# A layered state-space scan on one NeuronCore: the stores of y are issued by ScalarE's queue at the end of the period of their copies, in place of SyncE's queue one period later

## The chip, the core and the metric

The kernel runs on one core of a Trainium2 chip. The metric is the device time of one launch in microseconds (us). The engines are TensorE (PE in the profile, its weight loads PEld), VectorE (DVE), ScalarE (ACT), GpSimd (POOL) and SyncE (SP), which here only issues DMAs. Each engine runs its own instructions in the order in which they are written and waits on semaphores; an engine that issues a DMA does so in that same order.

## The reference

Three state-space layers over 64 sequences of 750 steps with 64 channels and 64 states, halved in length between layers, then a GRU and a mixture of experts:

```python
def _ssm_layer(x, A_log, Dp, W_dbc, W_dt, b_dt):
    A = -jnp.exp(A_log)
    dbc = jnp.einsum('ble,ce->blc', x, W_dbc)
    delta, Bm, Cm = jnp.split(dbc, [DT_RANK, DT_RANK + N_STATE], axis=-1)
    delta = jax.nn.softplus(jnp.einsum('blr,er->ble', delta, W_dt) + b_dt)
    dA = jnp.exp(delta[..., None] * A)
    dBx = (delta * x)[..., None] * Bm[:, :, None, :]
    def combine(c1, c2):
        a1, h1 = c1
        a2, h2 = c2
        return (a1 * a2, h1 * a2 + h2)
    _, hs = jax.lax.associative_scan(combine, (dA, dBx), axis=1)
    y = jnp.einsum('blen,bln->ble', hs, Cm)
    return y + Dp * x
...
for i in range(NUM_LAYERS):
    x = _ssm_layer(x, A_log[i], D[i], W_dbc[i], W_dt[i], b_dt[i])
    if i < NUM_LAYERS - 1:
        b, l, d = x.shape
        x = x[:, :l // 2 * 2].reshape(b, l // 2, 2, d).mean(axis=2)
```

The change touches only the scan (`ssm`). The tail (norms, GRU, experts) follows it.

## The kernel before

The scan goes through the sequence in chunks of T = 5 time steps for all 64 sequences: 150 chunks in layer 0, 75 in layer 1, 38 in layer 2, 263 in all. Each engine has a `period(p, ...)`, and in period p it works on several chunks at once:

- GpSimd (L341) multiplies the state of chunk p by its decay, in 10 half steps (two halves of the states for each time step); VectorE (L398) adds the new input to each half step, and, in every second one, first scales it in PSUM (L394). A half step needs the one two before it.
- ScalarE makes the decays of chunk p+1: 24 Exp instructions (L511), each from a bank psD that TensorE filled with delta times A (L602, `delta_broadcast`). TensorE may be two banks ahead. GpSimd starts chunk p+1 when all 24 are done. Between the Exps ScalarE has other work: Copy of C into cz (L471, step 1), the steps of softplus for chunk p+2 (L479 to L484 at step 3, the Ln L488 at step 4), two bf16 limbs (L499, L503), and four copies of y of chunk p-1 from psC to ysb (`evac`, L519, steps 5, 10, 15, 21). In layers 1 and 2 the first thing in a period is a Copy of xin with the factor 0.5 (L453), in layer 2 another into xq.
- TensorE has before the broadcast of step 0 a group of products (L544) for half step 1, which waits for VectorE's sums of the period before.
- VectorE adds relu to the Ln (L420, between half steps 2 and 3), which waits for L488, and makes the limbs of chunk p+2; the last one is L432.
- SyncE's queue issues all DMAs. In period p: five stores of y of chunk p-2 (`store_y`, L269), loads of the next x (`load_x` in layer 0, L198; `load_y` in layers 1 and 2, L216 and L217: four loads of y and two of x), `limbs_in` for chunk p+1 (ub, ua, rdx: 11 loads), `store_x` (L229), and `limbs_out` for chunk p+2: it waits for L432 and writes the limbs to DRAM (L236 to L238), then reads them back as rows (L243), which TensorE needs for its broadcasts of the next period.

`load_y` first waits for s_xs, VectorE's xin of the same period (L413), since it writes the buffers that L413 reads. Of ysb there is one buffer: the first copy of chunk c (`evac`, g == 0) waits until the stores of chunk c-1 have landed (s_y).

`plan` lays out single periods at the ends of a layer and loops of six periods between them: 24 iterations in layer 0, 11 in layer 1, 5 in layer 2. A loop turns back 23, 10 and 4 times. All engines run the same plan.

Names used below: "the last Exp" is the 24th of a period; "a turn" is a jump back to the head of a loop.

Of the kernel before, what the change touches and what calls it, by code (L numbers as in the profile page):

```python
# [10 lines left out]
HALF = 64  # L11
PAIRS = 32
T = 5
# [3 lines left out]
FIRST = [0, CHUNKS[0], CHUNKS[0] + CHUNKS[1]]  # L17
# [9 lines left out]
YG = 4  # L27
# [9 lines left out]
def layer_of(g):  # L37
    return 2 if g >= FIRST[2] else 1 if g >= FIRST[1] else 0


def ssm(nc, io):

    ctx = ExitStack()
    with ctx:
        def sb(name, shape, dt=FP32):
            return ctx.enter_context(nc.sbuf_tensor(name, shape, dt))
# [4 lines left out]
        def sem(name):  # L51
            return ctx.enter_context(nc.semaphore(name))

        xT, Alog, Dp, Wbd, Wdt, bdt, sel_d, id_d = (io[k] for k in ("xT", "Alog", "D", "Wbd", "Wdt", "bdt", "sel", "ident"))
        y_dram = [nc.dram_tensor(f"y{i}", [CHUNKS[i] * T, PAIRS, 128], FP32, kind="Internal").ap() for i in range(2)]
# [24 lines left out]
        ysb = sb("ysb", [128, YG, T * HALF])  # L80
# [25 lines left out]
        S = {n: sem(n) for n in (  # L106
            "s_const s_w0 s_w1 s_ea s_at s_as s_az s_ai s_al s_wb s_xq s_ud s_ux s_rdx0 s_rdx1 s_bt s_m s_dt s_q0 s_q1 s_q2 s_ua s_xt0 s_xt1 s_xt2 s_yl s_xp s_tr s_xo s_xs s_xin s_x1s s_zb s_za s_rz s_zl s_dl s_dd s_p0 "
            "s_r1 s_p1 s_p2 s_us s_row00 s_row01 s_row02 s_row10 s_row11 s_row12 s_um0 s_um1 s_cp s_cz s_db s_exp s_dxb s_u s_h s_c s_ev s_y").split()}
# [46 lines left out]
        def snap(eng, v):  # L155

            return v if isinstance(v, int) else eng.snap(v)
# [14 lines left out]
        def _(sp):  # L172
# [9 lines left out]
            def expand_A(l):  # L182
                for c in LIMB9:
                    for b in range(2):
                        at0 = (8 * c + 4 * b) * HALF * 128 + 64 * b
                        dst = alz[l, at0:at0 + 4 * 80 * 128].rearrange("(q r n) -> q r n", q=4, n=128)[:, 0:16, 0:HALF]
                        sp.dma_start(dst, as3[:, l, c // 3, :]).then_inc(S["s_ai"], 16)

            def limbs_of_A(l):
                sp.wait_ge(S["s_ai"], 18 * 16 * (3 if l else 1))  # L190
                sp.dma_start(al[:].rearrange("p e n -> p (e n)"), alz[l].rearrange("(p x) -> p x", p=128)).then_inc(S["s_al"], 16)

            def load_x(c, c0, k):

                at_c, used, used2 = snap(sp, c), snap(sp, c - 2), snap(sp, c * 2 - 4)
                wait(sp, S["s_cp"], used, c0 - 2)
                wait(sp, S["s_dd"], used2, 2 * (c0 - 2))
                sp.dma_start(xin[k][:], xT[bass.ds(at_c, 1), :, :].rearrange("c p n -> (c p) n")).then_inc(s_xt[k], 16)  # L198

            def load_y(c, c0, l):  # L200

                n, n0 = c - FIRST[l], c0 - FIRST[l]
                chunks = min(2, CHUNKS[l - 1] - 2 * n0)
                at_x = [snap(sp, n * 2 + v) for v in range(chunks)]
                at_t = [snap(sp, (n * 2 + v) * T) for v in range(chunks)]
                stored = snap(sp, (n * 2 + (FIRST[l - 1] + chunks)) * 80)
                x_stored = snap(sp, (n * 2 + chunks) * 16)
                used = snap(sp, c - FIRST[1])

                wait(sp, S["s_xs"], used, c0 - FIRST[1])  # L210
                sp.wait_ge(S["s_y"], stored)
                if l == 2:
                    sp.wait_ge(S["s_x1s"], x_stored)
                for v in range(chunks):
                    for a in range(2):
                        sp.dma_start(yld[:, 2 * a + v, :], y_dram[l - 1][bass.ds(at_t[v], T), 16 * a:16 * a + 16, :]).then_inc(S["s_yl"], 16)  # L216
                    sp.dma_start(xprev[:, :, v, :], x_dram[l - 1][bass.ds(at_x[v], 1), :, :].rearrange("c p (a x) -> (c p) a x", a=8)).then_inc(S["s_xp"], 16)  # L217
# [29 lines left out]
            def limbs_in(c, c0):  # L247

                k, free, there = c0 % 2, snap(sp, c * SLOTS - SLOTS), snap(sp, c * 16 + 16)
                wait(sp, S["s_dxb"], free, (c0 - 1) * SLOTS)  # L250
                sp.wait_ge(S["s_us"], there)
                for b in range(2):
                    src = ubd[k].rearrange("l x (b n) g -> b (l x) (n g)", b=2)[b].unsqueeze(0).broadcast_to([3, 12, HALF * T * 4])
                    sp.dma_start(ub[k][b:72:2, b, :, :], src).then_inc(s_um[k], 16)
                sp.wait_ge(S["s_ua"], there)
                for x in range(4):
                    for b in range(2):
                        src = uad[k, b, :, x].rearrange("l g e -> l (g e)").unsqueeze(1).broadcast_to([3, 3, HALF * T * 4])
                        sp.dma_start(ua[k][2 * x + b:72:8, x, :, :], src).then_inc(s_um[k], 16)
                sp.wait_ge(S["s_ux"], there)  # L260
                sp.dma_start(rdx[k][0:24, :, :], ux[k].rearrange("l (r e) x -> (l r) (e x)", e=16)).then_inc(s_rdx[k], 16)

            def store_y(c, c0, l):

                at_t, there = [snap(sp, (c - FIRST[l]) * T + t) for t in range(T)], snap(sp, c * YG + YG)
                sp.wait_ge(S["s_ev"], there)
                for t in range(T):
                    dst = y_dram[l][bass.ds(at_t[t], 1), :, :]
                    sp.dma_start(dst.rearrange("t (g j h) (b e) -> (t j h b) g e", j=4, h=2, b=2),  # L269
                                 ysb[t:128:8, :, t * HALF:(t + 1) * HALF]).then_inc(S["s_y"], 16)  # L270

            def period(p, k, ls, p0):

                if p0 == -3:
                    sp.wait_ge(S["s_w0"], 1)
                    for l in range(3):
                        sp.dma_start(alz[l].rearrange("(p x) -> p x", p=128), al[:].rearrange("p e n -> p (e n)")).then_inc(S["s_az"], 16)
                    load_x(0, 0, 0)
                    sp.wait_ge(S["s_as"], 5)
                    sp.wait_ge(S["s_az"], 48)  # L280
                    expand_A(0)
                    limbs_of_A(0)
                    sp.wait_ge(S["s_w0"], ZEROED)
                    sp.wait_ge(S["s_w1"], 4)
                if p0 + 1 in FIRST[1:]:
                    sp.wait_ge(S["s_exp"], (p0 + 1) * STEPS)
                    limbs_of_A(layer_of(p0 + 1))
                if p0 + 2 in FIRST[1:]:
                    l = layer_of(p0 + 2)
                    sp.wait_ge(S["s_zb"], p0 + 2)  # L290
                    sp.dma_start(wbd[:, 0:2, :], Wbd[:, 3 * l:3 * l + 2, :]).then_inc(S["s_wb"], 16)
                    if l == 2:
                        sp.dma_start(wbd[:, 2:3, :], Wbd[:, 8:9, :]).then_inc(S["s_wb"], 16)
                if 2 <= p0:
                    store_y(p - 2, p0 - 2, layer_of(p0 - 2))
                c, c0 = p + 2, p0 + 2
                l = ls[3]
                if ls[4] == 0 and p0 > -3:
                    load_x(p + 3, p0 + 3, (p0 + 3) % 3)
                if ls[4]:  # L300
                    load_y(p + 3, p0 + 3, ls[4])
                if ls[2] is not None:
                    limbs_in(p + 1, p0 + 1)
                if l is not None and l > 0:
                    store_x(c, c0, l)
                if l is not None:
                    limbs_out(c, c0)
                if p0 == 0:
                    expand_A(1)
                    expand_A(2)  # L310

            run(sp, period)
            sp.wait_ge(S["s_y"], 80 * TOTAL)
            sp.wait_ge(S["s_x1s"], 16 * (CHUNKS[1] + CHUNKS[2]))
# [123 lines left out]
        def _(act):  # L438
# [5 lines left out]
            def period(p, k, ls, p0):  # L444
                c, c0, l2 = p + 2, p0 + 2, ls[3]
# [4 lines left out]
                for i, (q, j, ne) in enumerate(GROUPS):  # L450
# [12 lines left out]
                    if i == CZ_STEP and ls[1] is not None:  # L463
# [5 lines left out]
                        for b in range(2):  # L469
                            h = slice(b * 64, b * 64 + 64)  # L470
# [37 lines left out]
                    if ls[2] is not None:  # L508
                        act.wait_ge(S["s_db"], (p + 1) * STEPS + (i + 1))
                        e0 = 16 * q + j  # L510
                        nc.scalar.activation(hb[ke][:, :, :, :, e0:e0 + ne].rearrange("p a t x e -> p (a t x) e"),  # L511
                                             psD[i % 2][:, 0:ne * COLS].rearrange("p (e c) -> p c e", e=ne),
                                             ACT.Exp).then_inc(S["s_exp"], 1)

            def evac(c, c0, g):
                act.wait_ge(S["s_c"], c * YG + (g + 1))
# [726 lines left out]
```

## Time and profile before

| | |
|---|---|
| median of 3 runs | 7409.08 us (7395.01 to 7424.6) |
| profiled execution, its own time | 7387.87 us |
| its span | 7386.1 us |
| GpSimd busy | 6179.8 us (84% of the span) |
| VectorE busy | 5901.6 us (80%) |
| TensorE busy | 5818.7 us (79%), granted clock 0.893 |
| ScalarE busy | 4773.4 us (65%) |
| q1, all DMAs of the program | 395.12 MB, 23.6% of 16 engines |

Busy times are sums over the whole span; GpSimd does nearly nothing in the last 15% of it, the tail, so its share within the scan is higher than 84%. Instructions that issue DMAs, wait or branch are not counted as busy, so SyncE has no busy time here, and its queue is read in the timeline. In the timeline a row is one or several instructions of a group: start, duration from the first to the last of them, engine, line, what is written and read, and in square brackets the idle time before with what ended it.

### The profile page before, as it was taken

The page shows a single profiled execution, that of the slowest core. Times are in us where ns is not written, and L with a number is a line of the kernel's source. Part 1 is how long each engine was busy: PE and PEld are TensorE (multiplying, and loading weights), DVE is VectorE, ACT ScalarE, POOL GpSimd, SP SyncE. Part 2 cuts the span into 40 slices and gives each one's busy share as a digit, 9 for nine tenths or more (in the row PEclk, how much of TensorE's full clock was granted, in tenths as well). Part 3 has the DMA queues.
Part 4 walks back from the last instruction along what each step waited for, and adds up shares of the span by engine and source line. Part 5 has one row for each costly group of instructions (what it writes and reads, how often), then busy time and mean ns, then how long its engine had stood idle before and what let it go on. Part 6 is the DMA issues. An engine that isn't in the chain of part 4 may idle for free. (4 is left out here: it accounts for less than half of the span.)

```text
span 7386.1 us, 167923 instructions
## 1 busy us (share of the span) xinstructions
PE 5818.7 (79%) x49385; PEld 3493.5 (47%) x49385; DVE 5901.6 (80%) x7664; ACT 4773.4 (65%) x11190; POOL 6179.8 (84%) x2677
## 2 busy tenths in 40 slices
PE   5887777877778777777777787777778778768879
PEld 3444444444444444444444444444444444436645
DVE  5888888888888888888888888888888888755578
ACT  5767766776777677677666676676667667533322
POOL 6999999999999999999999999999999999900000
PEclk9999999999999999999999998999999988965569
DMA  3222222222222222222333333333333333210000
GB/s 92 55 55 54 55 56 54 55 55 56 54 54 55 56 56 54 55 56 56 73 66 66 66 66 66 66 66 66 67 79 67 67 65 66 50 38 0 0 3 15
DMA packets 1411686, 406.21 MB, mean 55 GB/s; under 512 B 1220833, under 2 KB 1346804, under 8 KB 1410053
## 3 DMA queue, kind: packets, MB, share of 16 engines
q1 hardware_dynamic: 1410821, 395.12, 23.6%
q8 instruction: 488, 8.00, 0.5%
q14 instruction: 377, 3.09, 0.1%
HBM read 273.38 MB, written 121.48 MB: 53 GB/s over the span
## 5 line engine op out<-in xcount | busy, mean ns | idle before, releaser
L341 POOL TENSOR_TENSOR h<-h 128x1024 f32<-128x1024 f32 x2624 | 6126.1, 2379 | 249.9 <-DVE h L398 211.7
L511 ACT ACTIVATE h<-psD 128x480 f32<-128x480 f32 (+1 forms) x6312 | 3483.5, 592 | 1513.9 <-PE psD L602 1433.5
L398 DVE TENSOR_TENSOR h<-h,psX 128x1024 f32<-128x1024 f32 x2630 | 3200.0, 1220 | 1033.5 <-POOL h L341 689.8
L602 PE MATMUL psD<-row,al 128*128 128x160 bf16 x16832 | 2011.2, 243 | 758.2 <-ACT h L511 609.8
L602 PEld LDWEIGHTS psD<-row,al 128*128 128x128 bf16 x16832 | 1324.4, 101 | 1406.7 <-ACT h L511 1108.2
L614 PE MATMUL psC<-h,cz 128*32 128x320 f32 x16832 | 1659.6, 468 | 6.8 <-DVE h L398 4.0
L394 DVE TENSOR_TENSOR psX<-psX,bt 128x1024 f32<-128x1024 f32 x1315 | 1610.1, 1224 | 17.5 <-PE psX L544 16.7
L544 PE MATMUL psX<-rdx,sel 128*128 128x256 bf16 x5260 | 866.4, 288 | 541.8 <-DVE h L398 393.3
L544 PEld LDWEIGHTS psX<-rdx,sel 128*128 128x128 bf16 x5260 | 416.5, 99 | 1222.6 <-issue 759.3
L541 PE MATMUL psX<-ua,ub 128*128 128x256 bf16 x5260 | 874.7, 290 | 43.7 <-DVE h L398 30.6
L541 PEld LDWEIGHTS psX<-ua,ub 128*128 128x128 bf16 x5260 | 597.9, 151 | 495.7 <-issue 240.5
L519 ACT ACTIVATE ysb<-psC 128x320 f32<-128x320 f32 x1052 | 461.5, 439 | 61.3 <-PE psC L614 26.7
L819 POOL TENSOR_TENSOR hT<-hx,hT 128x352 f32 (+1 forms) x17 | 15.8, 929 | 575.8 <-ACT hx L1027 575.8
L614 PEld LDWEIGHTS psC<-h,cz 128*32 128x32 f32 x16832 | 339.6, 110 | 307.7 <-issue 46.2
L826 POOL TENSOR_TENSOR hcp<-hT,xnT 128x512 f32 (+1 forms) x12 | 15.3, 1274 | 274.1 <-PE bank L1155 260.7
L453 ACT ACTIVATE xin<-xin 128x160 f32<-128x160 f32 x113 | 38.0, 336 | 302.4 <-DVE xin L413 249.3
L887 DVE SCALAR_TENSOR_TENSOR un<-bank,bn,rt 64x64 f32<-64x64 f32 x187 | 54.4, 291 | 177.7 <-PE bank L1118 152.8
L571 PE MATMUL psS<-xin,wbd 128*128 128x160 f32 x526 | 165.8, 407 | 27.6 <-DMA xin<-xT_in 24.4
L479 ACT ACTIVATE zt<-psS,bd,wdt 128x160 f32<-128x160 f32 x263 | 127.5, 485 | 86.4 <-PE psS L572 84.7
L560 PE MATMUL psS<-xin,wbd 128*128 128x160 f32 x526 | 180.1, 438 | 3.8 <-DVE xin L413 2.6
L471 ACT ACTIVATE cz<-psS 64x160 f32<-64x160 f32 x526 | 172.2, 327 | 15.0 <-PE psS L560 3.5
L1117 PE MATMUL bank<-zn,whh 128*128 128x64 f32 x374 | 123.0, 432 | 70.9 <-DVE zn L895 70.9
(132 smaller groups left out, 4329.5 us busy)
## 6 DMA issues: line engine op xcount, KB each, us to landing
ub<-ubd SPq DMA_DIRECT2D x526, 90.0 KB
ua<-uad SPq DMA_DIRECT2D x2104, 22.5 KB
row<-ud SPq DMA_DIRECT2D x263, 157.5 KB
row<-ud SPq DMA_DIRECT2D x263, 135.0 KB
ud<-d SPq DMA_DIRECT2D x526, 60.0 KB, 1.9
y<-ysb SPq DMA_DIRECT2D x1315, 16.0 KB, 2.5
yld<-y SPq DMA_DIRECT2D x450, 40.0 KB
row<-ud SPq DMA_DIRECT2D x263, 67.5 KB
```

The source lines that it names most:

```text
L341: nc.gpsimd.tensor_tensor(now, now, before, ALU.mult).then_inc(S["s_u"], 1)
L394: nc.vector.tensor_tensor(spread, spread, b_t, ALU.mult).then_inc(S["s_m"], 1)
L398: nc.vector.tensor_tensor(now, now, new, ALU.add).then_inc(S["s_h"], 1)
L471: nc.scalar.activation(cz[kc][h, :, 0:3:2, 8 * b:8 * b + T].rearrange("p (x a) h t -> p x a h t", a=2), psS[h, zone].rearrange("p (x t a h ...
L511: nc.scalar.activation(hb[ke][:, :, :, :, e0:e0 + ne].rearrange("p a t x e -> p (a t x) e"), psD[i % 2][:, 0:ne * COLS].rearrange("p (e c) ...
L519: nc.scalar.activation(ysb[:, g, :], psC[:, 0:T * HALF], ACT.Copy).then_inc(S["s_ev"], 1)
L541: last = nc.tensor.matmul(out, ub[k][:, :, :, g].rearrange("p b n -> p (b n)"), ua[k][:, :, g, :], start=True, stop=True)
L544: last = nc.tensor.matmul(psX[:, s % 2, j // 2, 256 * (j % 2):256 * (j % 2) + 256], sel[:, j, :], one, start=True, stop=True)
L560: nc.tensor.matmul(psS[:, zone], wbd[:, C_ + ls[1] % 2, :], xin[k][:], start=True, stop=True).then_inc(S["s_cp"], 1)
L571: nc.tensor.matmul(psS[:, zone], wbd[:, Z, :], xin[kx][:], start=True, stop=True)
L602: last = nc.tensor.matmul(psD[i % 2][:, v * COLS:(v + 1) * COLS], al[:, 16 * q + j + v, :], row[k][:, j + v, :], start=True, stop=True)
L614: last = nc.tensor.matmul(psC[32 * j:32 * j + 32, 0:T * HALF], czv[:, 4 * g + j, 16 * h:16 * h + 32], hb[k][:, 2 * g + j // 2, :, 2 * (j % ...
```

## The change

`store_y` is removed from SyncE's program. ScalarE gets the same function, with the same five DMAs, the same addresses and the same semaphore s_y, and calls it at the end of its `period(p, ...)` for chunk p-1, whose four copies it made in that period. Before, SyncE issued the stores of chunk p-1 near the head of period p+1. The waits on s_y (in `evac`, `load_y` and at SyncE's end) are as before.

```diff
@@ SyncE
-            def store_y(c, c0, l):
-
-                at_t, there = [snap(sp, (c - FIRST[l]) * T + t) for t in range(T)], snap(sp, c * YG + YG)
-                sp.wait_ge(S["s_ev"], there)
-                for t in range(T):
-                    dst = y_dram[l][bass.ds(at_t[t], 1), :, :]
-                    sp.dma_start(dst.rearrange("t (g j h) (b e) -> (t j h b) g e", j=4, h=2, b=2),
-                                 ysb[t:128:8, :, t * HALF:(t + 1) * HALF]).then_inc(S["s_y"], 16)
...
-                if 2 <= p0:
-                    store_y(p - 2, p0 - 2, layer_of(p0 - 2))
@@ ScalarE, end of period()
+
+                if ls[0] is not None:
+                    store_y(p - 1, p0 - 1, ls[0])
+
+            def store_y(c, c0, l):
+
+                at_t = [snap(act, (c - FIRST[l]) * T + t) for t in range(T)]
+                act.wait_ge(S["s_ev"], c * YG + YG)
+                for t in range(T):
+                    dst = y_dram[l][bass.ds(at_t[t], 1), :, :]
+                    act.dma_start(dst.rearrange("t (g j h) (b e) -> (t j h b) g e", j=4, h=2, b=2),
+                                  ysb[t:128:8, :, t * HALF:(t + 1) * HALF]).then_inc(S["s_y"], 16)
```

On ScalarE, the end of period 1 and the first instructions of layer 0's loop (period 2), before the change. ysb is the buffer of y, h the state with its decays, psC and psD banks of PSUM:

```order
L519 ACTIVATE ysb<-psC 128x320
L511 ACTIVATE h<-psD 128x160x2 x3
L145 UNCONDITIONAL_BRANCH
L145 ISA
L153 ISA
```

and with it:

```order
L520 ACTIVATE ysb<-psC 128x320
L500 ACTIVATE h<-psD 128x160x2 x3
L513 DMA y<-ysb 16x4x64 x5
L145 UNCONDITIONAL_BRANCH
L145 ISA
L153 ISA
```

The five stores stand between the last Exp and whatever ScalarE does next; at the end of a loop's sixth period this is the branch. On SyncE, from the end of one period (uad) into the next, where layer 1's loads begin (yld, xprev), before:

```order
L245 DMA uad<-u 80x6x64
L269 DMA y<-ysb 16x4x64 x5
L216 DMA yld<-y 80x1x128 x2
L217 DMA xprev<-xT_in 128x8x20
L216 DMA yld<-y 80x1x128 x2
```

and with the change:

```order
L245 DMA uad<-u 80x6x64
L216 DMA yld<-y 80x1x128 x2
L217 DMA xprev<-xT_in 128x8x20
L216 DMA yld<-y 80x1x128 x2
```

The stores are gone from there; everything behind them in SyncE's period keeps its order.

## Rows read from the trace of the kernel before

**Rows 1.** Busy time by stretch: length, then each engine's busy time (instructions), clock, DMA.
```profile
300.00:3500.00 3200.00, 2542.05 (x23541) 1492.83 (x23537) 2650.34 (x2961) 2255.08 (x5247) 3137.42 (x1346) 0.94 0.24 55
3800.00:5400.00 1600.00, 1259.28 (x11523) 738.52 (x11522) 1327.09 (x1607) 1103.89 (x2577) 1500.21 (x643) 0.92 0.31 66
5600.00:6300.00 700.00, 561.01 (x5040) 331.39 (x5037) 580.72 (x703) 492.67 (x1152) 656.23 (x282) 0.90 0.31 66
```
**Rows 2.** Waits of SyncE's queue: 300 to 3500, then 3800 to 5500 (total, times, longest).
```profile
SPq L236 <- DVE d L432: 623.3, 135, 5.2
...
SPq L236 <- DVE d L432: 8.9, 11, 1.5
```
**Rows 3.** Timeline of a period of layer 1 (start, us, engine, line, operation, count).
```profile
4220.32 3.96 SPq L269 DMA_DIRECT2D y<-ysb  x5
...
4220.62 0.34 ACT L453 ACTIVATE xin<-xin 128x160 f32<-128x160 f32 x1 [2.30 <-DVE xin L413]
...
4222.36 0.58 PE L602 MATMUL psD<-row,al 128*128 128x160 bf16 x3 [2.03 <-DMA row<-ud]
4222.73 0.82 PE L560 MATMUL psS<-xin,wbd 128*128 128x160 f32 x2
...
4224.65 1.91 SPq L216 DMA_DIRECT2D yld<-y  x2
...
4229.03 2.39 POOL L341 TENSOR_TENSOR h<-h 128x1024 f32<-128x1024 f32 x1 [1.25 <-DVE h L398]
...
4232.33 2.37 POOL L341 TENSOR_TENSOR h<-h 128x1024 f32<-128x1024 f32 x1 [0.92 <-DVE h L398]
```
**Rows 4.** Waits, 3800 to 6400 us: TensorE's for rows.
```profile
PE psD L602 <- DMA row<-ud: 76.0, 57, 3.0
```
**Rows 5.** Timeline at the head of a period of layer 0.
```profile
3002.64 3.77 SPq L269 DMA_DIRECT2D y<-ysb  x5
...
3003.47 9.35 POOL L341 TENSOR_TENSOR h<-h 128x1024 f32<-128x1024 f32 x4 [0.34 <-ACT h L511]
...
3005.33 0.48 PE L560 MATMUL psS<-xin,wbd 128*128 128x160 f32 x2
...
3005.53 0.57 ACT L511 ACTIVATE h<-psD 128x480 f32<-128x480 f32 x1 [2.23 <-PE psD L602]
...
3009.18 0.32 ACT L488 ACTIVATE psS<-zt 128x160 f32<-128x160 f32 x1
...
3011.73 0.33 DVE L420 TENSOR_TENSOR psS<-psS,rz 128x160 f32<-128x160 f32 x1
```
**Rows 6.** All stores of y: duration in ns (min/median/max), and time to landing.
```profile
L269 SPq DMA_DIRECT2D y<-ysb x1315: 553/567/1963, 122.2 to 6461.2; - x188
...
DMA to landing us min/median/max: 1.8/2.5/9.4
```
**Rows 7.** Timeline of a period of layer 0 with a longer hole on ScalarE.
```profile
1052.85 0.57 ACT L511 ACTIVATE h<-psD 128x480 f32<-128x480 f32 x1 [3.35 <-PE psD L602]
...
1061.95 2.37 POOL L341 TENSOR_TENSOR h<-h 128x1024 f32<-128x1024 f32 x1 [0.48 <-DVE h L398]
```
**Rows 8.** Timeline at a turn of layer 0's loop: ScalarE, then GpSimd.
```profile
1268.50 0.58 ACT L511 ACTIVATE h<-psD 128x480 f32<-128x480 f32 x1 [4.86 <-PE psD L602]
...
1274.24 2.38 POOL L341 TENSOR_TENSOR h<-h 128x1024 f32<-128x1024 f32 x1 [0.97 <-DVE h L398]
1277.67 11.72 POOL L341 TENSOR_TENSOR h<-h 128x1024 f32<-128x1024 f32 x5 [1.05 <-DVE h L398]
```
**Rows 9.** Timeline at a turn of layer 1's loop: ScalarE.
```profile
4296.08 0.34 ACT L453 ACTIVATE xin<-xin 128x160 f32<-128x160 f32 x1 [5.27 <-issue]
4299.22 0.57 ACT L511 ACTIVATE h<-psD 128x480 f32<-128x480 f32 x1 [2.81 <-PE psD L602]
```
**Rows 10.** Waits of the whole span: ended by issue, ScalarE's and TensorE's.
```profile
PE psX L544 <- issue: 136.9, 37, 4.7
...
ACT xin L453 <- issue: 53.1, 11, 5.8
```

## The prediction

> **What bounds the kernel now.** I read the views from coarse to fine. First the busy time by stretch [rows 1]: in every stretch of the scan GpSimd has the largest sum, 3137.42 of 3200 us while layer 0 runs. One GpSimd product with its share of idle time takes 3200 / 1346 = 2.377 us in layer 0, 1600 / 643 = 2.488 in layer 1 and 700 / 282 = 2.482 in layer 2. Ten of them make a period, so a period of layers 1 and 2 is 1.1 us longer than one of layer 0, with the same GpSimd work. A gain can only be idle time of GpSimd: about 0.5 us a period in layer 0 (2.0% of 23.8), about 1.5 in the later ones (6.2% of 24.9). A loss has to reach GpSimd too.
>
> Next, who waits on SyncE's queue [rows 2]. In layer 0 the queue waits 623.3 us for VectorE's third limb (L432) over some 134 periods, 4.6 us a period: it has time to spare. In layer 1 that wait is 8.9 us in 64 periods: the queue is full and comes late to the limbs. The period at 4220 [rows 3] shows what follows: SyncE, done late with the row loads, spends 3.96 us on the five stores, and TensorE stands 2.03 us for the row before it can make the first broadcast of the next period; GpSimd loses 1.25 + 0.92 = 2.17 us. There are 57 such waits in the two later layers, 76.0 us [rows 4].
>
> Then ScalarE. It makes the decays of chunk p+1 in period p, and GpSimd's first product of the next period starts right behind its last Exp (3003.47, 0.34 us idle) [rows 5]. After that last Exp ScalarE stands 2.23 us until TensorE has the first broadcast, since TensorE waits for VectorE's last sum of the old period. That hole is where the five stores now go.
>
> **The change part by part.** *ScalarE's issue time.* SyncE needs 3.77 us for five stores [rows 5], 0.567 us median for one issue and the rest for registers [rows 6]. No trace shows ScalarE issuing. I take the same 3.8 us, because the descriptors are the same. From below it could be 5 x 0.553 = 2.8 us (the shortest issue, no registers), from above 5 x 1.963 = 9.8 us (the longest); the nearest row is SyncE's five in a row. ScalarE's own wait, for its last copy three Exps back, is free. The issue can begin as soon as the last Exp (0.45 us) is handed over, so I let it end 3.6 us behind that Exp. Everything of ScalarE's next period queues behind it: the first Exp (in layer 1 the Copy of xin), then cz, |z|, Ln; TensorE waits for these, then VectorE and GpSimd.
>
> What lies beside other work: 2.23 of the 3.6 us fills the hole; the first Exp starts 1.4 us later than at 3005.53. The first thing that VectorE wants from ScalarE is the Ln of L488, done at 9.50 and used at 11.73 (L420) [rows 5]: 2.23 us of slack against 1.4 of delay, so such a period costs nothing. Further down ScalarE has idle time to catch up (its busy time is 2255.08 / 134.6 = 16.8 us of 23.8, plus 3.8 is 20.6) [rows 1]. In periods where the hole is already 3.35 us the Ln is just in time and GpSimd already loses 0.48 [rows 7]; there the delay is 3.6 - 3.35 = 0.25 us, and all of it is lost. In layers 1 and 2 a Copy of xin comes first (2.30 us of hole) and takes some 0.3 us of the slack. I charge 0.25 us in three quarters of about 220 ordinary periods: **+40 us**. Bounds: 0, if all is hidden; and, if a late ScalarE costs what a late row costs (hole 3.35 us: 0.48 lost [rows 7]; a hole of 4.6, from 4220.62 - 2.30 to 4222.36 + 0.58: 2.17 lost [rows 3]; a slope of 1.3), 0.48 + 0.25 x 1.3 = 0.8 us each, +176 us. I stay near zero because in the late-row period TensorE itself stood still and then took 0.82 us for the two products of L560, against 0.48 in the period of rows 5; a late ScalarE leaves TensorE its first two broadcasts and y products to do.
>
> *Loop turns.* Every sixth period ScalarE branches back, and then nothing runs on it for a while: the first Exp comes 4.86 us behind the last one, and GpSimd loses 0.97 + 1.05 = 2.02 us [rows 8]. In layer 1 the Copy of xin stood 5.27 us for "issue" and the Exp 8.41 us in all (5.27 + 0.34 + 2.81 less an overlap of 0.01) [rows 9]. This time belongs to the branch (11 such waits of ScalarE make 53.1 us, 4.8 each; TensorE's 37 make 136.9, 3.7 each [rows 10]). The stores stand ahead of the branch, so they are added to it and nothing hides them: hole 3.6 + 3.7 to 4.8 + 0.1 = 7.4 to 8.5 us in place of 4.86, 2.5 to 3.6 us more. Layer 0 turns 23 times: 58 to 84 us; I take 67, nearer the low end, since ScalarE will no longer fetch at the same moment as TensorE. Layer 2 turns 4 times: +10. Layer 1's 10 turns already have 8.41 us: 0. Sum **+77 us**, bounds +58 and +120.
>
> The Trainium skill (Runtime: NRT & Kernel Launch, section "Instruction fetch mechanics") says that prefetch is sequential and that a taken branch to a block outside the window stalls for a fetch by DMA. By that the stall starts at the branch and cannot overlap the stores, which is how I summed it; were the next block fetched ahead, this term would be at or below zero. The trace agrees in that ScalarE is idle at every turn.
>
> *SyncE's relief.* Five issues of 3.8 to 4.0 us leave the head of each period. In layer 0 they only lengthen a wait of 4.6 us: nothing. In layer 1 the next loads (yld) need VectorE's xin, which ScalarE reads at 4220.62, but go out at 4224.65 [rows 3]: the chain up to the row loads moves ahead by up to 4.0 us, then meets the limb's own time, and TensorE's wait of 2 us for the row goes. What is late next is VectorE's limb, as in layer 0. Price: if layers 1 and 2 came down to layer 0's period, (2.488 - 2.377) x 10 x 75 = 83 and (2.482 - 2.377) x 10 x 38 = 40, 123 us together; about 38 of it belongs to loop turns (10 of 3.3 us and 4 of some 1.2) and stays. That leaves 85; TensorE's waits for rows are 76.0 [rows 4]. I take **-75 us**; bounds -123 (turns too) and -50 (short waits cost GpSimd nothing).
>
> The Trainium skill (DMA: Bandwidth & Descriptors, section "Issuing engines are not separate DMA queues") says that starting DMAs from a second engine saves only the sequencer's time, usually small. Here that time is 4 of a full queue's 24 us; by "small" the relief would be near zero and the result about 7525 us.
>
> *The stores' landing.* They land 2.5 us after issue [rows 6], the last one some 5.5 us behind the last Exp; the copy that writes ysb again stands behind the Ln of L488, which comes 5.88 us behind that Exp now (3009.18 against 3005.53 - 2.23) [rows 5] and later after the change. Nothing.
>
> Sum: +40 + 77 - 75 = +42 us. The profiled execution took 7387.87 us, so it would be 7430; the median of the runs shown is 21 us above it, so the forecast is **7451 us**.
>
> **The rivals.** *Faster: the relief rules.* The turns of layer 1 (8.41 us of hole) shrink too, since their extra 3.3 us may be late rows, and ScalarE's fetch alone is short: -123 + 58 + 20 = -45, 7364 us. For it: the full queue in rows 2. Against it: TensorE's own stall at these turns.
> *Slower, the late Exp is not absorbed.* The first Exp of each period is 1.4 us late and the slack of 2.23 us is eaten up by cz and |z|; it decides as soon as the Ln is later than L420 in most periods. +176 + 77 - 75 = +178, 7587 us. For it: the 0.48 us already lost at a hole of 3.35.
> *Slower, an issue on ScalarE costs more than on SyncE.* At 1.1 us each the five take 5.5 us, 1.7 more; the slack is gone, about 0.9 us in 220 periods and 1.7 in 37 turns: +42 + 198 + 63 = +303, 7712 us. Against it: same descriptors.
> *Nothing to see.* The terms cancel within 15 us: 7409.
>
> **How the numbers follow.** Forecast case (7425 to 7485 us) 0.50; relief rules 0.17; not absorbed 0.13; dearer issue 0.11; cancel 0.09. The range 7365 to 7610 leaves out most of the dearer issue and half of the fastest case. A measurement of this kernel can tell 0.5%, 37 us: the limits are 7372 and 7446. The forecast case lies across the upper one: of its 0.50 I give 0.30 above. Slower: 0.30 + 0.13 + 0.11 = 0.54; faster 0.12; the same 0.34.
>
> **What would show it.** In the profile of the changed kernel: five store issues on ScalarE's queue in about 3.8 us behind the last Exp; a hole of 3.6 us on ScalarE in ordinary periods and of 7.4 to 8.5 at turns; GpSimd's idle time at turns of layer 0 up from 2.0 to about 4.9 us; no more TensorE waits for row loads; SyncE waiting for L432 in layer 1; and 2.38 us for a product with its idle time in layer 1 apart from the turns. I am wrong if an issue takes over 1 us, if L420 waits for the Ln in most periods, or if the hole at turns doesn't grow.

## The result, and the profile after

| | before | after |
|---|---|---|
| median of 5 runs each | 7409.08 us (7395.01 to 7424.6) | 7355.37 us (7350.24 to 7365.14) |
| profiled execution: its time, its span | 7387.87, 7386.1 us | 7355.37, 7353.6 us |
| TensorE's granted clock | 0.893 | 0.898 |

The ratio of the times is 0.9929, 95% interval 0.991 to 0.9947. The forecast was 7451 us with a range from 7365 to 7610: the change made the kernel 0.7% faster, where "slower" had the largest chance, and the median lies 10 us below the range. The medians differ by 53.7 us, the two profiled executions by 32.5: the one profiled of before was 21 us under the median and under all five timed runs, while that of after is at its median. The periods below are those of the profiled pair, so they account for the 32.5 us and not for the other 21, which lie between executions of the same kernel. The code moved up by 11 lines: L330, L387 and L500 of the profile after are L341, L398 and L511 of before, and ScalarE's stores are L513.

First the windows (length, then busy time and instructions of TensorE, its weight loads, VectorE, ScalarE and GpSimd, clock, DMA), which answer to [rows 1]:

```profile
300.00:3500.00 3200.00, 2538.28 (x23291) 1478.11 (x23292) 2621.55 (x2928) 2215.16 (x5191) 3102.06 (x1332) 0.93 0.23 54
3800.00:5400.00 1600.00, 1278.37 (x11858) 751.82 (x11860) 1364.45 (x1658) 1120.08 (x2651) 1545.48 (x663) 0.94 0.32 68
5600.00:6250.00 650.00, 520.02 (x4777) 305.68 (x4777) 550.05 (x668) 459.31 (x1091) 622.13 (x267) 0.93 0.32 67
```

A GpSimd product with its share of idle time now takes 3200 / 1332 = 2.402 us in layer 0 (before 2.377), 1600 / 663 = 2.413 in layer 1 (2.488) and 650 / 267 = 2.434 in layer 2 (2.482). The change costs in layer 0 and gains in the other two.

The stores of the whole run, on ScalarE's queue (durations in ns, min/median/max), answer to [rows 6]:

```profile
L513 ACTq DMA_DIRECT2D y<-ysb x1315: 560/569/1808, 110.5 to 6426.8; - x188
...
DMA to landing us min/median/max: 1.8/2.4/9.3
```

ScalarE issues a store in 0.569 us where SyncE took 0.567, and it lands as fast. An ordinary period of layer 0 (timeline; [rows 5 and 7] of before):

```profile
1099.28 3.56 ACTq L513 DMA_DIRECT2D y<-ysb  x5
1103.12 0.57 ACT L500 ACTIVATE h<-psD 128x480 f32<-128x480 f32 x1 [3.51 <-PE psD L603]
...
1106.78 0.32 ACT L477 ACTIVATE psS<-zt 128x160 f32<-128x160 f32 x1
```

The hole behind the last Exp is 3.51 us, and the profile names TensorE as its end, which had its bank ready at 1102.37: what really held the Exp were the five issues, until 1102.84. The Ln begins 3.66 us behind the first Exp. In [rows 5] that was 9.18 - 5.53 = 3.65, but in half of layer 0's ordinary periods of before, and in most of the later layers', it was more, which will matter below. A turn of layer 0 ([rows 8] of before):

```profile
1266.07 4.43 ACTq L513 DMA_DIRECT2D y<-ysb  x5
1274.55 0.57 ACT L500 ACTIVATE h<-psD 128x480 f32<-128x480 f32 x1 [8.13 <-POOL h L330]
```

and GpSimd there:

```profile
1273.97 2.35 POOL L330 TENSOR_TENSOR h<-h 128x1024 f32<-128x1024 f32 x1 [0.26 <-DVE h L387]
1278.40 2.38 POOL L330 TENSOR_TENSOR h<-h 128x1024 f32<-128x1024 f32 x1 [2.09 <-DVE h L387]
1281.93 9.37 POOL L330 TENSOR_TENSOR h<-h 128x1024 f32<-128x1024 f32 x4 [1.14 <-DVE h L387]
```

The issues end at 1270.50, and only then the branch lets ScalarE stand, up to 1274.3. GpSimd loses 0.26 + 2.09 + 1.14 = 3.49 us where it lost 2.02. The stores and the stall of the branch add up, as forecast.

TensorE's waits for rows from 3800 to 6350 us (total, times, longest; [rows 4]), then the waits of SyncE's queue from 3800 to 5500 us ([rows 2]):

```profile
PE psD L603 <- DMA row<-ud: 0.7, 2, 0.5
```

```profile
SPq L211 <- DVE xin L402: 215.6, 63, 4.1
SPq L236 <- DVE d L421: 57.1, 18, 5.5
```

76.0 us became 0.7. SyncE now stands idle 3.4 us in nearly every period of layer 1, at its first wait (for VectorE's xin, 63 times), and only seldom at the limb.

To put a price on each part I cut both traces into periods, from the end of one chunk's last Exp to the end of the next one's. "Idle" is GpSimd's idle time in a period, "hole" ScalarE's from the last Exp to the next first one; means in us. A turn is here the period that begins with the jump back, an ordinary period any other; the few at the start of the program and at the ends of the layers are left out:

```
                 ordinary period                     turn
             n   length  idle  hole        n   length  idle  hole
layer 0 before 120  23.40   0.17  2.82       23   25.73   1.93  5.12
        after  120  23.31   0.12  3.51       23   27.79   3.89  7.80
layer 1 before  64  24.08   0.83  3.50       10   29.08   5.24  8.25
        after   64  23.36   0.16  3.66       10   28.54   4.72  7.92
layer 2 before  32  24.39   1.16  3.84        4   26.76   3.05  6.18
        after   32  23.45   0.25  4.05        4   29.14   5.56  9.13
```

By these: layer 0's ordinary periods -11 us, its turns +47, layer 1's ordinary periods -46, its turns -5, layer 2's -30 and +10. The sum is -35 us; the spans differ by -32.5. This table and those below are worked out from the traces' rows, each with its own count of periods.

### The profile page after: what moved, and what is told of

It is laid out like the page before. It is cut to its first block and busy times, and to the rows that moved or that the text cites. A ratio compares the mean times of both kernels' runs of the same rounds, so it can differ in the third digit from the quotient of the medians.

```text
span 7353.6 us, 167685 instructions
## 1 busy us (share of the span) xinstructions
PE 5801.8 (79%) x49385; PEld 3468.3 (47%) x49385; DVE 5893.1 (80%) x7664; ACT 4729.2 (64%) x11190; POOL 6172.1 (84%) x2677
## 5 line engine op out<-in xcount | busy, mean ns | idle before, releaser
L330 POOL TENSOR_TENSOR h<-h 128x1024 f32<-128x1024 f32 x2624 | 6118.5, 2376 | 220.4 <-DVE h L387 195.9
L500 ACT ACTIVATE h<-psD 128x480 f32<-128x480 f32 (+1 forms) x6312 | 3485.7, 594 | 1408.7 <-PE psD L603 1158.1
L387 DVE TENSOR_TENSOR h<-h,psX 128x1024 f32<-128x1024 f32 x2630 | 3203.5, 1220 | 1010.6 <-POOL h L330 752.9
L1016 ACT ACTIVATE rt<-bank,brz 64x64 f32<-64x64 f32 x187 | 57.6, 308 | 186.8 <-PE bank L1118 186.8
```

What stands on the lines that cost most here:

```text
L330: nc.gpsimd.tensor_tensor(now, now, before, ALU.mult).then_inc(S["s_u"], 1)
L387: nc.vector.tensor_tensor(now, now, new, ALU.add).then_inc(S["s_h"], 1)
```

## The experiments

Theory A: the gain is SyncE's relief in layers 1 and 2, the loss is the stores at the turns, and five issues in an ordinary period are just covered. The rivals: B, the gain comes with the transfers' place in time and not with the queue; C, the late first Exp costs time in each period and is only outweighed. In all the ratios below the kernel before is 1.

### The change in some layers only

Layer 0 alone:

```diff
@@ ScalarE, end of period()
-                if ls[0] is not None:
+                if ls[0] == 0:
                     store_y(p - 1, p0 - 1, ls[0])
@@ SyncE, head of period(), with store_y as before
+                if 2 <= p0 and layer_of(p0 - 2) > 0:
+                    store_y(p - 2, p0 - 2, layer_of(p0 - 2))
```

> ScalarE issues the stores in layer 0 only; in layers 1 and 2 SyncE does, as before. Theory (SyncE's relief in layers 1 and 2 brings the gain, loop turns cost): without the relief the 23 turns of layer 0 cost about 2 us each (+47) and its 120 ordinary periods give about 0.1 each (-11): profiled execution about 7388 + 36 = 7424 us, ratio 1.005. TensorE's waits for row loads stay near 76 us. Rival (the forecast's late first Exp costs 0.25 us in each ordinary period): 7388 + 47 + 30 = 7465, ratio 1.010. Rival (the gain has nothing to do with SyncE and comes from ScalarE's side in every layer): ratio below 1.0.

Measured: 7410.08 us beside 7392.82, ratio 1.0028 (1.0018 to 1.0039). That is less loss than the theory's 1.005, and neither rival fits (1.010, or below 1.0). The turns cost 27.18 us here, not the 27.79 of the full change.

Layers 1 and 2 alone (`if ls[0]:` on ScalarE, `== 0` on SyncE):

> ScalarE issues the stores in layers 1 and 2 only; in layer 0 SyncE does, as before. Theory: the relief of 76 us in ordinary periods and 5 in layer 1's turns, less 10 at layer 2's turns: 7388 - 71 = 7317 us in the profiled execution, ratio 0.990; TensorE's waits for rows near 0; holes at layer 0's turns back at 5.1 us. Rival (forecast: the late Exp eats part of it): 7388 - 75 + 10 + 25 = 7348, ratio 0.9945. Rival (gain comes from every layer alike): about 0.996.

Measured: 7324.44, ratio 0.9908 (0.9896 to 0.9921). The parts have opposite signs, +17 and -68 us, and together make the change's -0.7%. In the first, layer 0's ordinary periods are 23.34 us and layer 1's are as before (24.02); in the second, layer 1's are 23.38 and layer 0's as before (23.42, turns 25.73). So the gain is all in layers 1 and 2 and the loss in layer 0.

### The stores at turns left to SyncE

```diff
+        late = set()       # periods whose stores ScalarE would issue right at a branch
+        for item in plan():
+            if item[0] == "loop":
+                late |= {item[1] - 1, item[1] + PER * item[2] - 1}
+                late |= {item[1] + PER - 1}
@@ SyncE
+                if p0 - 1 in late:
+                    store_y(p - 2, p0 - 2, layer_of(p0 - 2))
@@ ScalarE
-                if ls[0] is not None:
+                if ls[0] is not None and p0 not in late:
```

> The changed kernel, but the stores that would stand ahead of a jump back to a loop's head (and those of the period just before a loop) are issued by SyncE at the head of the next period, as before the change; all others by ScalarE. Theory (stores ahead of a branch are not hidden): the hole at layer 0's turns returns from 7.8 to about 5.1 us, GpSimd's idle time there from 3.9 to 1.9, 23 x 2.0 + 4 x 2.4 = 57 us less than the changed kernel's profiled execution: about 7298 us, ratio to the kernel before 0.9855. Rival (the turns are long for another reason, such as ScalarE's longer program): the hole stays at 7.8 and the ratio near 0.993.

Measured: 7318.12, ratio 0.9895 (0.988 to 0.991). That is 0.3% below the change by the ratios (34 us by the spans of the two profiles), less than the 57 us expected. The turns of layer 0 are back at 25.68 us (idle 1.92, hole 5.27): the 47 us came back whole. But its ordinary periods went from 23.31 to 23.45, 120 x 0.14 = 17 us. With SyncE's stores they are 23.42 (the kernel with the change in layers 1 and 2 alone). So in layer 0 the late first Exp costs 0.03 x 120 = 4 us, against C; and the periods between the long turns had been a little shorter. What is known of that stands in the last section.

These ordinary periods are of two kinds, and the granted clock of TensorE is what tells them apart. Below are the head of a period, that is its first four products (L544), and the window of the next microseconds, whose last three numbers are the granted clock, the DMA share and GB/s; both in the kernel before, in the period of [rows 7] and in that of [rows 5]:

```profile
1051.40 1.01 PE L544 MATMUL psX<-rdx,sel 128*128 128x256 bf16 x4 [1.83 <-DVE h L398]
1051.40:1054.00 2.60, 2.60 (x16) 1.94 (x20) 1.73 (x2) 1.08 (x3) 2.60 (x2) 0.50 0.27 85
```

```profile
3004.67 0.61 PE L544 MATMUL psX<-rdx,sel 128*128 128x256 bf16 x4 [1.32 <-DVE h L398]
3005.00:3008.00 3.00, 3.00 (x32) 2.27 (x30) 2.08 (x2) 2.42 (x6) 3.00 (x2) 1.00 0.29 87
```

The first has a clock of 0.50, the lower of the two levels (1.2 GHz), the second 1.00 (2.4 GHz). Counting a head as slow when its four products take over 0.85 us, the 120 ordinary periods of layer 0 divide like this (means in us; "slack" is the time from the end of the Ln to VectorE's add that reads it):

```
                           fast head                  slow head
                       n  length  hole  slack     n  length  hole  slack
stores on SyncE       70  23.20   2.49  1.71     50  23.73   3.35  0.29
on ScalarE, turns not 67  23.20   3.51  0.88     53  23.76   3.51  0.31
```

The first row is the kernel with the change in layers 1 and 2 alone, the second the one of this experiment; their turns in layer 0 are alike. Behind a fast head the stores use up half of the slack and the period stays as long; behind a slow head the hole was 3.35 us already, the five issues fit in it but for 0.16 us, and the period grows by 0.03 us.

### More stores on ScalarE: how much is covered

One store more behind the five, then two (the kernel with two ran first), into a buffer that nobody reads. The waits on s_y count them too:

```diff
+                for t in range(1):        # 2 in the second kernel
+                    act.dma_start(y_more[t:t + 1].rearrange("t (g j h) (b e) -> (t j h b) g e", j=4, h=2, b=2),
+                                  ysb[t:128:8, :, t * HALF:(t + 1) * HALF]).then_inc(S["s_y"], 16)
```

> The changed kernel with one more store behind the five, to a DRAM tensor that nothing reads (6 issues a period, 0.75 us more). With two more, 216 ordinary periods lost 0.9 us in layer 0, 1.3 in layer 1 and 2.1 in layer 2. Theory (a slack of 0.6, 0.4 and 0.1 us at the median has to be used up first): 0.15 us in layer 0's 120 periods, 0.4 in layer 1's 64, 1.1 in layer 2's 32, and 0.6 in 37 turns: 18 + 26 + 35 + 22 = 100 us over the changed kernel, about 7455 us, ratio 1.006 to 1.010. Rival (the loss grows evenly with the issue time, half of that with two): 165 us more, 7520, ratio 1.017.

Measured: 7434.92 beside 7384.68, ratio 1.0071 (1.0055 to 1.0086): inside the theory's 1.006 to 1.010, and not the even loss of the rival.

> The changed kernel with two more stores of the same form behind the five, to a DRAM tensor that nothing reads (7 issues a period, 1.5 us more). Asks where the slack of the late Exp ends. Theory (slack between the Ln and L420 is 0.6 us at the median of layer 0, 0.4 in layer 1, 0.1 in layer 2 in the changed kernel, and ScalarE has nothing to catch up with before it): about 0.9 to 1.3 us lost in each of 216 ordinary periods, 190 to 280 us, and 37 turns x 1.1 = 40: 7585 to 7675 us, ratio to the kernel before 1.027 to 1.039. Rival (ScalarE's idle time later in the period absorbs it): only the turns, +40 to +55, ratio about 0.999.

Measured: 7690.1 beside 7392.82, ratio 1.0404 (1.0386 to 1.0422), above what was expected: the second store costs far more than the first.

VectorE's waits for the Ln over the whole run (total, times, longest; one of them, of 22 us, is at the start of the program), in the kernel before, then with five, six and seven stores on ScalarE:

```profile
DVE psS L420 <- ACT psS L488: 55.6, 62, 22.3
```

```profile
DVE psS L409 <- ACT psS L477: 44.8, 22, 22.6
```

```profile
DVE psS L410 <- ACT psS L478: 52.9, 50, 22.7
```

```profile
DVE psS L410 <- ACT psS L478: 80.5, 155, 23.0
```

Five issues even lower the number of these waits, since in layers 1 and 2 the row is no longer late; the sixth brings it nearly back, the seventh makes it 155 of 263 periods. Layer 0's ordinary periods show why (means in us):

```
                      last Exp to   first Exp   last Exp   slack   length of
                      first Exp     to Ln       to Ln              a period
stores on SyncE       2.82          4.29        7.11       1.19    23.40
five on ScalarE       3.51          4.01        7.52       0.70    23.31
six                   4.23          3.80        8.03       0.16    23.67
seven                                                              24.17
```

The first Exp is 0.69 us later with five stores, the Ln only 0.40 us: a ScalarE that starts later finds TensorE's banks ready and the short waits between its first instructions go. That and the slack take up the five stores; with the sixth both are used up. The add of VectorE starts straight behind the Ln (0.03 us) in 1 of these 120 periods with five stores, in 46 with six and in 119 with seven. In layer 1 even the Ln is earlier than before (7.70 us behind the last Exp against 8.21), because TensorE no longer waits for the row.

### SyncE's five issues put back

ScalarE stores as in the change, and SyncE issues five others of the same number of descriptors (16 x 4 lines of 256 bytes, a constant into a buffer that nobody reads) where its stores used to stand:

```diff
@@ SyncE, head of period()
+                if 2 <= p0:
+                    more = snap(sp, p * 80 - 160)
+                    wait(sp, S["s_m2"], more, p0 - 2)
+                    for t in range(T):
+                        sp.dma_start(y_more[t], sel[t:128:8, :, :]).then_inc(S["s_m2"], 16)
```

> The changed kernel (stores of y on ScalarE), and SyncE's queue gets five other stores of the same descriptor size at its old place, from a constant tile to a DRAM tensor that nothing reads. ScalarE does all it does in the changed kernel, SyncE has no relief. Theory (the gain is SyncE's queue time in layers 1 and 2): the waits for row loads come back (70 us or more), ordinary periods of layer 1 go from 23.4 back to about 24.1, and the run costs 80 us more than the changed kernel: about 7435 us, ratio to the kernel before 1.004. Rival (the gain is in ScalarE's side or in where the stores collide): the ratio stays near 0.993.

Measured: 7425.99 beside 7384.68, ratio 1.0055 (1.0042 to 1.0069), 1.3% above the change. SyncE's and TensorE's waits in layer 1, 3800 to 5500 us:

```profile
SPq L237 <- DVE d L428: 2.5, 3, 1.2
```

```profile
PE psD L610 <- DMA row<-ud: 24.2, 22, 2.1
```

and TensorE's from 3800 to 6350, with layer 2:

```profile
PE psD L610 <- DMA row<-ud: 26.0, 25, 2.1
```

The queue is full again (2.5 us of waits for the limb, where the change has 57.1 and before had 8.9), and the late rows are back in part: 24.2 us in layer 1, where before had 42.8. Layer 1 takes 1812.4 us in place of 1780.5 (before 1832.0): 32 of the 51 us come back, an ordinary period is 23.76 us and not the 24.1 expected. In layer 2 hardly anything does, neither time (869.8 us against 867.1) nor late rows (26.0 - 24.2 = 1.8 us), and there the queue isn't quite full: from 5600 to 6300 us it waits 18 us for the limb and xin, where before it waited for neither. The five have no addresses in registers and no wait for a copy, and take 3.2 to 3.4 us at the median, where SyncE's own took 3.75. Layer 0, which should not have felt it, lost 29 us, nearly all at its turns (28.71 us against 27.79). So the total came out near the 7435 us expected partly by luck: some 30 of the 62 us between the spans are a loss at turns that the theory did not have. For layer 1 the time of the queue is shown as the cause of most of the gain, with one reserve: the five also add transfers that neither of the other kernels has. How much of layer 2's 30 us is queue time and how much the place of the transfers (B) stays open, and so does the loss at the turns.

### Fewer turns

If the turns price the change, then with half of them it must gain more. Loops of twelve periods, in the kernel before and in the changed one, in every engine's program:

```diff
-                n = (b - a + 1) // 6
+                n = (b - a + 1) // PER        # PER = 12
...
-                        for j in range(6):
-                            period(i * 6 + (a + j), (a + j) % 3, layers(a + j), a + j)
+                        for j in range(PER):
+                            period(i * PER + (a + j), (a + j) % 3, layers(a + j), a + j)
```

> The kernel before with loops of 12 periods in place of 6 (26 turns become 11 in layer 0, 11 become 4 in layer 1, 4 become 1 in layer 2). Before loses 2.3 us at a turn of layer 0 (25.7 against 23.4), 5.0 in layer 1 (29.1 against 24.1) and 2.4 in layer 2, so 12 to 15 turns fewer in layer 0 give some 28 to 35 us, 6 or 7 in layer 1 some 30 to 35, 3 in layer 2 some 7: together 65 to 77 us, ratio 0.990 to 0.991. If the stall at a turn grew with the length of the loop's code, it would be less: 0.995 or above.

Measured: 7340.91 beside 7399.02, ratio 0.992 (0.9906 to 0.9933): 58 us, a little under the 65 to 77 expected. (The loops turn back 23, 10 and 4 times with six periods; the 26, 11 and 4 above are a slip.)

> The changed kernel, its stores at turns on ScalarE too, with loops of 12 periods. The change as it stands loses 4.5 us at a turn of layer 0, 5.2 in layer 1 and 5.7 in layer 2; 12 to 13 turns fewer, 6 fewer and 3 fewer give 54 + 31 + 17 = some 100 us on top of its 0.993, but TensorE's heads in ordinary periods of layer 0, seldom slow while the stores stand at turns, may be slow more often with half the turns, up to 10 us against: ratio 0.980 to 0.982. Beside the kernel before with the same loops the change would then gain 0.9 to 1.0 per cent, where with loops of six it gains 0.7. If the price of the stores at turns did not depend on the turns, the two would stay 0.7 per cent apart.

Measured: 7254.08, ratio 0.9802 (0.9789 to 0.9816). With loops of twelve the change gains 1 - 7254.08 / 7340.91 = 1.2%, with loops of six 0.7%. That is a little more than the 0.9 to 1.0% expected, and the windows say where some of it comes from. 3800 to 5400 us, layer 1, loops of twelve with SyncE's stores:

```profile
3800.00:5400.00 1600.00, 1284.33 (x11630) 757.13 (x11623) 1341.39 (x1621) 1114.94 (x2599) 1515.33 (x649) 0.91 0.31 67
```

and with ScalarE's:

```profile
3800.00:5400.00 1600.00, 1292.87 (x12009) 760.50 (x12009) 1387.32 (x1684) 1137.02 (x2688) 1572.14 (x675) 0.94 0.33 70
```

A product costs 2.465 against 2.370 us. Layer 1's ordinary periods of the kernel before grew from 24.08 to 24.46 us with the longer loops, and TensorE's waits for rows from 76.0 to 94.1 us:

```profile
PE psD L604 <- DMA row<-ud: 94.1, 65, 3.3
```

So in layer 1 there is more for the change to relieve. Why is not shown: that a turn lets the full queue catch up fits the loops of six, where the period behind a turn takes 23.27 us and the next three 24.44, 24.12 and 25.30, but not those of twelve, where it takes 24.78.

Then the best of both: the stores at turns left to SyncE, with loops of twelve and of twenty-four.

> As the kernel that leaves the stores around turns to SyncE (0.9895), but with loops of twelve periods: 11, 4 and 1 turns in place of 23, 10 and 4. Theory (a turn of layer 0 costs 25.7 - 23.4 = 2.3 us, one of layer 1 5.2, one of layer 2 4.7, and it goes with the turn): 12 x 2.3 + 6 x 5.2 + 3 x 4.7 = 73 us less: about 7245 us, ratio 0.980. Rival (fetching code costs the same when it runs straight on): ratio stays at 0.9895.

Measured: 7227.58 beside 7384.68, ratio 0.9791 (0.9778 to 0.9805).

> The same with loops of twenty-four periods: 5, 1 and 0 turns. Theory: against the twelve-period loops 6 x 2.3 + 3 x 5.2 + 1 x 4.7 = 34 us less: about 7211 us, ratio 0.9755. Rival (a longer program meets its own fetch stalls): no better than the twelve-period loops.

Measured: 7211.6, ratio 0.9767 (0.9753 to 0.978). That is 16 us less than with twelve, half of the 34 expected. This is the fastest version, 1.6% below the change by the ratios (0.9767 / 0.9929). GpSimd works 3167.05 of 3200 us in layer 0 and 1577.99 of 1600 in layer 1, 99% of both, at 2.353 and 2.356 us a product: little is left to gain here without less work for GpSimd.

## Why the prediction was wrong

The forecast for the profiled execution was +42 us and the outcome -32.5. (The forecast for the median added 21 us, the distance of the median of before from its profiled execution; after had no such distance, so 21 of the 96 us by which the median was missed come from there and not from a step.) Its steps:

- *What an issue costs*: right. 0.569 us an issue, five in 3.56 us behind the last Exp, a hole of 3.51 in layer 0. The rival "an issue on ScalarE costs more" had no part.
- *SyncE's relief, -75 us*: right in size. Layers 1 and 2 outside turns gained 46 + 30 = 76, TensorE's waits for rows went from 76.0 to 0.7 us. That the two numbers agree so well is partly luck: the queue is shown as the cause for layer 1 only. Of my two signs one was off: SyncE waits for xin and not for the limb, and in layer 1 a product took 2.41 us with its turns. Without the turns a period is 23.36 us, so the product is at 2.34, even below the promised 2.38.
  The Trainium skill (DMA: Bandwidth & Descriptors, section "Issuing engines are not separate DMA queues") calls the sequencer's time that a second issuing engine saves "usually small relative to the DMA itself". The trace agrees with that: 0.57 us an issue, 2.4 to 2.5 us to landing. The prediction left out the second half of the sentence when it made a near-zero relief of it: on a full queue, nearly 4 us a period went with 76 us in all.
- *The late first Exp, +40 us*: this step failed. It charged 0.25 us, all lost, in three quarters of the ordinary periods. Measured: 120 periods of layer 0 went down by 11 us, and by the two kernels whose turns in layer 0 are alike the term is 4 us. I had read the hole and the slack from one period each. [rows 5] is a period with a fast head, and its 1.4 us of delay against 2.23 of slack was judged rightly: such periods cost nothing. [rows 7] is one with a slow head. In the kernel before only 40 of the 120 have a hole of over 3.3 us, all 40 behind slow heads, and not three quarters; the stores lengthen such a hole by 0.16 us at the mean, not 0.25, and some 0.3 us of slack is left there, where I had put none. In layers 1 and 2, where a period of before lost more, the relief gave the Ln more than the stores took (7.70 us behind the last Exp in layer 1, not 8.21). I also laid the 0.82 us of L560 in [rows 3] to TensorE's stand; the period of [rows 7], without a late row, has the same 0.82 us, at a granted clock of 0.50. The upper bound of +176 was too high by its own working too: it charged the 0.48 us that the kernel before loses already. The rival "the late Exp is not absorbed" has its point just beyond: the sixth store.
- *The turns, +77 us*: right in mechanism, too large. Measured +47 in layer 0, -5 and +10 in the others. The hole came out as forecast (7.80 us mean, 7.4 to 8.5 forecast), but it started from 5.12 and not from the 4.86 of the one turn that I read, and each microsecond of hole cost GpSimd 1.96 / 2.68 = 0.73 us, not one: idle time rose from 1.93 to 3.89 us. ScalarE's stall behind the branch also shrank (last section).
  The Trainium skill (Runtime: NRT & Kernel Launch, section "Instruction fetch mechanics") says that a taken branch outside the prefetched window stalls for a fetch; the trace agrees: from the branch, which ScalarE reaches after its last store, to its next instruction are 3.62 us.
- *The rivals*: "the relief rules" (7364 us) came out nearest by number, but not for its reason: the holes at layer 1's turns shrank by 0.33 us, not by 3.3, and their gain was 5 us of the 33 it counted on there.
- *Sum*: 40 + 11 = 51 us of the error lie in the ordinary periods' term, 77 - 52 = 25 in that of the turns: 76 of the 77 us between the forecast of +42 and the periods' sum of -35. Of the 51, 40 - 4 = 36 are the late first Exp, and the other 15 the cheaper slow heads (last section), which no step had. Where gains and losses of 75 us each stand against one another, terms priced at single periods don't settle the sign.

## What to carry to other kernels

An issue of such a store took 0.57 us on SyncE and on ScalarE alike, so it is worth moving from a full queue to a hole, but measure the hole and the slack behind it over all periods (median and quartiles, and by the granted clock), not in one. Keep such work away from a loop's branch, where nothing hides it: leaving those periods to the old queue gave 0.3%. In this kernel, whose engines stall at every turn, a longer loop body paid more than any of this: loops of twelve gave 0.8% before the change and 1.3% after it.

## What the runs showed of the hardware that I had not expected

- ScalarE's stall behind a taken branch depends on what else goes on. In layer 0 the median from the branch to the next instruction is 5.00 us in the kernel before and 5.07 with the change in layers 1 and 2 alone, where all engines branch together; it is 3.62 us after the change and 3.20 with the change in layer 0 alone, where ScalarE branches some 4 us later than TensorE. That they then don't fetch at the same time is the likely reason, but it wasn't tried by itself.
- TensorE's first four products of a period of layer 0 (L544) mostly take 0.61 us or 1.01 us, and in the kernel before the granted clock is 0.50 to 0.56 during the slow heads (mean 0.50, the level of 1.2 GHz) and 0.64 to 1.00 during the fast (mean 0.99, with few below the level of 2.4 GHz). TensorE's idle time before them hardly tells which it will be: 1.36 to 1.83 us before slow heads, 1.31 to 1.83 before fast heads. The slow heads are 45 of 120 in the kernel before, 50 and 53 in the two kernels whose turns in layer 0 are as before, but 40 and 33 in the two with the stores at these turns. In the kernel before a period with a slow head is 23.72 us long, one with a fast head 23.22; after the change they are 23.44 and 23.25. So the 11 to 17 us that the ordinary periods of layer 0 gained after the change, and lost again when the turns were mended, lie nearly all in those with a slow head: there are fewer of them, and each is shorter. Why a longer stand at the turns should do that stays open.
